# Lower halves of a normalised input: subtracted at the end of the table stage instead of between the halves of the edge lists

### What is the reference?

```python
edge_index = jnp.stack([src, dst])                 # dst is sorted
h = jnp.maximum(_layernorm(x, axis=-1), 0.0)       # this first norm is what the change touches
x = x + _L0_gnn_ref(h, src, dst, ...)              # 2 layers: segment_sum(h[col], row), dense, batch norm
h = jnp.maximum(_layernorm(x, axis=-1), 0.0)
x = x + _L1_gnn_ref(h, src, dst, ...)              # 4 layers
h = jnp.maximum(_layernorm(x, axis=-1), 0.0)
x = x + _L2_gnn_ref(h, edge_index, edge_attr_32, ...)
h = jnp.maximum(_layernorm(x, axis=-1), 0.0)
x = x + _L3_gnn_ref(h, edge_index, ...)            # 2 layers
```

### Which lines change?

The four subtractions leave `first_stage`; the same four instructions stand at the end of VectorE's part of `build_tables`. So that the rows outlive the first stage, `xn` becomes a tensor of the whole program, and the network's buffer `B` is laid over it. To make room, two small tensors of `layer_norm` (`rstd`, `middle`) become local to it, without another change to their use.

```diff
-        xn = sb("xn", [P, NL, D], F32)
+        xn = k.xn[:, :].rearrange("p (n f) -> p n f", f=D)
...
-                def rests(i):
-                    a, b = XQ[i]
-                    dve.wait_ge(hi_ok.h, hi_ok.at(i + 1))
-                    V.scalar_tensor_tensor(k.hs[:, a:b, 1, :], xn[:, a:b, :], 2.0 ** LN_SCALE, k.hs[:, a:b, 0, :],
-                                           ALU.mult, ALU.subtract).then_inc(lo_ok.h, 1)
...
                 windows(0)
-                for i in range(4):
-                    rests(i)
                 windows(1)
...
                 V.tensor_scalar(n_spill[:, :], k.spilled[0:1, 0:1], float(E), None, ALU.mult).then_inc(n_out.h, 1)
+                for a, b in XQ:
+                    V.scalar_tensor_tensor(k.hs[:, a:b, 1, :], k.xn[:, a * D:b * D].rearrange("p (n f) -> p n f", f=D),
+                                           2.0 ** LN_SCALE, k.hs[:, a:b, 0, :], ALU.mult, ALU.subtract)
...
-        k.middle = sb("middle", [NCH, 2, CH], BF16)
...
-        k.rstd = sb("rstd", [NCH, 2, CH], F32)
...
+        k.xn = sb("xn", [P, NL * D], F32)
...
-        k.B, k.C = (big(n) for n in "BC")
+        k.B, k.C = k.xn[:, 0:NP], big("C")
```

More of the change, by code:

```diff
@@ L248, in first_stage @@
         stat_ok, std_ok, inv_ok, y_ok = k.sem("stat_ok"), k.sem("std_ok"), k.sem("inv_ok"), k.sem("y_ok")
-        hi_ok, lo_ok, y_out = k.sem("n_hi"), k.sem("n_lo"), k.sem("y_out")
+        hi_ok, y_out = k.sem("n_hi"), k.sem("y_out")
         e_in, e_pads, e_out = k.sem("e_in"), k.sem("e_pads"), k.sem("e_out")
@@ L583, in first_stage @@
     k.retire(x_in0=16, x_in1=16, x_in2=16, x_in3=32, x_pad=1, x_T=NGRP, x_copied=NGRP, stat_ok=4, std_ok=4, inv_ok=4,
-             y_ok=NL, n_hi=4, n_lo=4, y_out=80, e_in=96, e_pads=2, e_out=32, iotas=3, w_rows=1, firsts_T=2, rows_ok=1,
+             y_ok=NL, n_hi=4, y_out=80, e_in=96, e_pads=2, e_out=32, iotas=3, w_rows=1, firsts_T=2, rows_ok=1,
              offs_ok=NWG, w_count=NWG, chunk_in=16, pair_ok=2, spill_out=32, edge_ok=1, judged=1, seen_ok=3,
@@ L933, in wave @@
         return range(w * WCH, (w + 1) * WCH)
-    with nc.Block() as block:
+    with (nc.sbuf_tensor(f"rstd{k.next()}", [WCH, NW, CH], F32) as rstd,
+          nc.sbuf_tensor(f"halfway{k.next()}", [WCH, NW, CH], BF16) as halfway, nc.Block() as block):
         if edges is not None:
@@ L1011, in _ @@
                 dve.wait_ge(rooted.h, rooted.at(w + 1))
-                root, hi = k.rstd[0:WCH, w, :], k.parts[0:WCH, w, :]
+                root, hi = rstd[0:WCH, w, :], k.parts[0:WCH, w, :]
                 V.reciprocal(root, root).then_inc(inverse.h, 1)
@@ L1018, in _ @@
                 dve.wait_ge(middle.h, middle.at(w + 1))
-                V.tensor_tensor(k.parts[64:64 + WCH, w, :], root, k.middle[0:WCH, w, :], ALU.subtract
+                V.tensor_tensor(k.parts[64:64 + WCH, w, :], root, halfway[0:WCH, w, :], ALU.subtract
                                 ).then_inc(inverse.h, 1)
@@ L1037, in root @@
                 act.wait_ge(var.h, var.at((w + 1) * WCH))
-                A.activation(k.rstd[0:WCH, w, :], k.bank[2 + w][0:WCH, 0:CH], ACT.Sqrt, bias=k.eps[0:WCH, 0:1]
+                A.activation(rstd[0:WCH, w, :], k.bank[2 + w][0:WCH, 0:CH], ACT.Sqrt, bias=k.eps[0:WCH, 0:1]
                              ).then_inc(rooted.h, 1)
@@ L1048, in split @@
                 act.wait_ge(inverse.h, inverse.at(4 * w + 3))
-                A.activation(k.middle[0:WCH, w, :], k.rstd[0:WCH, w, :], ACT.Copy).then_inc(middle.h, 1)
+                A.activation(halfway[0:WCH, w, :], rstd[0:WCH, w, :], ACT.Copy).then_inc(middle.h, 1)
                 act.wait_ge(middle.h, middle.at(w + 1))
-                A.activation(k.parts[32:32 + WCH, w, :], k.middle[0:WCH, w, :], ACT.Copy).then_inc(moved.h, 1)
+                A.activation(k.parts[32:32 + WCH, w, :], halfway[0:WCH, w, :], ACT.Copy).then_inc(moved.h, 1)
             split(0)
```

### Where does the old version spend its time?

One profiled execution on the slowest core, in us unless ns is written; L12 is line 12 of the kernel. 1 busy time (PEld: TensorE's weight loads), 2 busy tenths in 40 slices (PEclk: granted clock), 3 DMA queues, 4 the chain that ended last, 5 costly groups with the idle time before them and its releaser, 6 DMA issues. The chain is left out here.

```text
span 3257.2 us, 44403 instructions
## 1 busy us (share of the span) xinstructions
PE 2946.8 (90%) x18801; PEld 1741.0 (53%) x18801; DVE 1049.0 (32%) x1859; ACT 732.3 (22%) x1173; POOL 1114.2 (34%) x1012
## 2 busy tenths in 40 slices
PE   1799979997899869999999999999899877999998
PEld 1688835553444335555555555554355664555554
DVE  5999922224100261111121111113311383222122
ACT  4799912123100230000000000001100283111000
POOL 5000013330000004653562563564166201563564
PEclk9999989998999989999999999999899997999999
DMA  7244599994466126656656665664566313665665
GB/s 259 55 130 131 161 236 164 172 167 88 122 151 146 37 78 200 181 166 168 179 164 167 181 178 160 172 168 123 144 169 180 89 54 90 178 181 159 175 173 154
DMA packets 768365, 492.60 MB, mean 151 GB/s; under 512 B 362500, under 2 KB 749836, under 8 KB 767568
## 3 DMA queue, kind: packets, MB, share of 16 engines
q1 hardware_dynamic: 705362, 395.76, 50.0%
q0 software_dynamic: 30112, 62.69, 6.9%
q10 hardware_dynamic: 32702, 31.44, 3.2%
HBM read 334.89 MB, written 76.82 MB: 126 GB/s over the span
## 5 line engine op out<-in xcount | busy, mean ns | idle before, releaser
L2168 PE MATMUL acc<-tbuf,hs 128*128 128x448 fp8e4 x8232 | 1610.4, 355 | 34.0 <-DVE B L2339 11.9
L2135 POOL DMA_INDIRECT grow<-hrows,glist x882 | 940.3, 1066 | 807.9 <-PE acc L2193 407.7
L2168 PEld LDWEIGHTS acc<-tbuf,hs 128*128 128x128 f16 x8232 | 801.8, 98 | 772.2 <-issue 64.1
L2304 DVE TENSOR_TENSOR edge_loc<-iota,gdl 128x768 f16<-128x768 bf16 x147 | 140.0, 956 | 778.7 <-PE acc L2193 694.8
L1627 PE MATMUL acc<-tbuf,hs 128*128 128x512 fp8e4 (+1 forms) x1300 | 283.0, 372 | 13.9 <-DMA tbuf<-table 13.9
L711 ACT ACTIVATE stage<-quad 128x784 fp8e4<-128x784 f32 x392 | 289.9, 828 | 8.3 <-PE quad L731 5.4
L731 PE MATMUL quad<-K,S 128*128 128x196 bf16 x1568 | 277.1, 249 | 15.7 <-DVE K L655 10.7
L735 PE MATMUL deg<-K,S 128*128 128x196 bf16 x1568 | 275.9, 247 | 0.0
L1500 PE MATMUL acc<-tbuf,hs 128*128 128x512 fp8e4 (+1 forms) x1300 | 266.8, 369 | 0.7 <-issue 0.7
L2273 ACT ACTIVATE H<-B,vectors 128x448 f32<-128x448 f32 (+2 forms) x56 | 37.4, 668 | 828.9 <-DVE B L2344 637.7
L1500 PEld LDWEIGHTS acc<-tbuf,hs 128*128 128x128 f16 x1300 | 123.5, 98 | 143.9 <-issue 3.5
(11 more groups left out here) (296 smaller groups left out, 1996.8 us busy)
## 6 DMA issues: line engine op xcount, KB each, us to landing
tbuf<-table SPq DMA_DIRECT2D x294, 448.0 KB
tbuf<-table SPq DMA_DIRECT2D x294, 336.0 KB
table<-stage SPq DMA_DIRECT2D x6, 5488.0 KB
grow<-hrows,glist POOLq DMA_INDIRECT x882
hrows<-hs SPq DMA_DIRECT2D x28, 448.0 KB
feat<-in_edge_attr_dram ACTq DMA_DIRECT2D x27, 448.0 KB, 6.9
C<-factors ACTq DMA_DIRECT2D x2, 3136.0 KB, 12.7
table<-stage SPq DMA_DIRECT2D x2, 2744.0 KB
```

Source lines behind the costliest of these rows:

```text
L2135: g.indirect_dma_start(out=grow[:, n % 2, t, :], out_offset=None, in_=k.hrows[l % 2], in_offset=bass.IndirectOffsetOnAxis(k.glist[:, i // ...
L2168: mm = T.matmul(acc(s, h), rows[l % 2][:, g * US + r, part, :], counts[:, (r - lo) * STRIP + h * HALF:(r - lo) * STRIP + (h + 1) * HALF], ...
L2304: V.tensor_tensor(hot[:, n % 2, :, :], k.iota[:, 0:P].unsqueeze(1).to_broadcast([P, GH, P]), k.gdl[:, i // GU, i % GU * GH:(i % GU + 1) * ...
```

### What were the times without the change?

| | before |
|---|---|
| median of 3 runs | 3238.84 us (3234.78 to 3243.38) |
| profiled execution, its own time | 3259.04 us |
| span of the profile | 3257.2 us |
| TensorE busy | 2946.8 us (90% of the span) |
| VectorE busy | 1049.0 us (32%) |
| ScalarE busy | 732.3 us (22%) |
| GpSimd busy | 1114.2 us (34%) |
| mean granted TensorE clock | 0.964 of full speed |

### What happened to the run time?

About level: a run takes 0.25% less time than it did.

| | before | after |
|---|---|---|
| median | 3237.7 us, 10 runs (3231.64 to 3243.38) | 3229.91 us, 10 runs (3223.84 to 3233.23) |
| ratio of the times | | 0.9975, 95% interval 0.9964 to 0.9986 |
| profiled execution, its own time | 3259.04 us | 3232.14 us |
| first product of the network starts | 433.47 us | 426.80 us |

The kernel is 0.25% faster: 3237.7 x 0.0025 = 8.1 us, with the interval from 4.5 to 11.7 us.

What follows compares the result with a forecast made beforehand. Until about 104 us one engine at a time was taken to set the pace, VectorE during the subtractions. The sum was 3238.84 - 6.9 + 0 = 3231.9 us, predicted as 3232 us, range 3226 to 3239 us.

Steps and rivals of the forecast that it cites:

- their 6.9 us: First stage, VectorE: the four subtractions lie on the path before the second half of the edge lists; moving them saves 6.9 us.
- Would the data be there?: First stage: the edge windows lie in SBUF 5 us ahead, so the second half could start at 85.05 us.
- Is the new place free?: End of the table stage: 7.03 us of subtractions are hidden in VectorE's 12.20 us of idle time, adding 0.
- the forecast's strongest way to a slower kernel: End of the table stage: slowed subtractions or VectorE's late arrival return all 6.9 us and some 3 us of delay: 3242 us.
- A reserve that was named too large: End of the table stage: 5.2 us of VectorE's idle time are left after the moved subtractions.
- the sum: Whole kernel: 3238.84 us less 6.9 us in the first stage, plus 0 at the table stage's end, gives 3231.9 us.
- what keeps the block open: End of the table stage: the block can't close before the store of the degrees, issued until 413.21 us, has landed.

### Why was the prediction right?

**The main cause: the four subtractions stood in VectorE's chain ahead of the table stage, and now stand behind a wait that is longer than they are.** It was forecast that their 6.9 us come off the first stage, since the second half of the edge lists waits for nothing but VectorE. After the change the second half starts at 85.68 instead of 91.99 us, and the first product of the network at 426.80 instead of 433.47 us: 6.67 us. With the subtractions put back between the halves and all the rest of the change kept, the second half stood 6.94 us behind their start again, and the kernel took 3236.35 us, 0.9997 of the kernel before (interval 0.9985 to 1.0009).

**The 0.3 us between 6.94 and 6.67.** The first half's last instruction started at 84.67 us after and at 84.04 us before (timeline of 56 to 104 us), 0.63 us later in that execution:

```profile
84.04 1.09 DVE L395 TENSOR_TENSOR loc<-low,dl 128x896 bf16<-128x896 int32 x1
```

With the subtractions put back it started at 84.65 us, so the delay has nothing to do with where they stand. Nor need it come from the layout: in the kernels that leave the subtractions out or make them twice at the end of the table stage, and are the same as the change up to here, it started at 83.64 and 84.26 us. Single executions differ by 1.03 us at this point, so the 6.67 us, a difference of two single traces, is uncertain by something like that; the 6.94 us isn't, as it is read within one. By the end of the table stage a part of the 0.63 us had been made up (398.15 against 404.81 us, 6.66 us).

**Would the data be there?** The forecast read the empty DMA slices from 80 us on as: all windows have landed, 5 us early. The second half then started 1.01 us behind the start of the first half's last instruction (84.67 and 85.68 us), with no wait shown. This step held.

**Is the new place free?** It was forecast that 7.03 us fit into VectorE's 12.20 us of idle time at the end of the table stage. From the last small instruction to the network's first one it takes 12.34 us before, 12.36 us after, and 12.35 us in a kernel that subtracts nothing and fills the halves with zeros from GpSimd; that kernel took 3227.4 us, 0.9976 of before, the ratio of the change. The new place is free. Nor did the subtractions slow down beside the running store of the table, as the forecast's strongest way to a slower kernel had it: they took 7.01 us there against 7.03 us before.

**A reserve that was named too large.** The forecast left 5.2 us of idle time over. The row shows 5.29 us, but not all of it can be used: in a kernel that makes the subtractions twice there, the network began 1.28 us behind VectorE's end, and 7.06 us more of work cost 3.06 us. The usable reserve is 4.0 us. No term of the sum hung on that.

**Whose wait it was.** The forecast named the store of the degrees as what keeps the block open. In the kernel after, that store is issued until 406.53 us. The trace gives the last 2.3 us of SyncE's waiting to the store of the table; the queue's own waits of the kernel after (engine and line, waited for, us in total, times, longest) say:

```profile
SPq L634 <- DMA table<-stage: 2.3, 1, 2.3
```

SyncE waits for both there, and no run separates them. The DMA slices of the kernel after, 403 to 412 us, speak for the table:

```profile
DMA  9999999999999999999999810000000000002100
```

The queues are full until about 408 us, at 227 to 245 GB/s. The last store of the table is 2744 KB and the degrees are 24.5 KB, an estimated 0.1 us at that rate, so nearly all that moved until then was the table. That the degrees hold the block open isn't shown; no term of the sum hung on it. The longest piece of SyncE's own work in the stretch is neither: issuing the store of the single number `n_spill` takes 7.14 us in each of the traces, and why it takes that long isn't shown.

That VectorE isn't the last is shown by the doubled subtractions. That SyncE is the last is read from the trace, where TensorE, ScalarE and GpSimd have their last rows of the stage ahead of 398 us.

**The size.** The forecast was 3231.9 us from a median of 3238.84 us; ten runs give 3229.91 us against 3237.7 us. The 6.67 us of the trace lie inside the measured 4.5 to 11.7 us. Whether the change gives anything beyond the first product can't be told from these runs: the rest would be about 1 us, and the layout alone measured 0.9997 of before, with an interval of 0.9985 to 1.0009 that is wider than that.

**The price of the four instructions** is the same in both places, 7.03 and 7.01 us: 1.75 and 1.74 us for each of the three with 1536 columns, 2.02 and 2.00 us for the one with 1792. The Trainium skill, "VectorE: DVE Perf Modes", section "The perf-mode tier table", has `tensor_tensor` on fp32 in SBUF at its basic rate, 2293 ns for 2048 elements; scaled by elements, an estimate from that page is 1.72 us for 1536. The trace agrees with 1.75 us, though the instruction here is `scalar_tensor_tensor` and one operand is fp16. The Trainium skill, "Perfetto Trace Analysis", section "Optimization Strategy", advises to look within a stage for what the waiting work depends on and to let that start sooner; 6.67 us on an engine that is busy for 32% of the whole span agree with it.

### What carries over to other kernels?

Look in a serial stage for work whose reader comes much later, and for a place ahead of that reader where its engine waits for another one anyway; busy shares of the whole span show neither. The room at the end of a block is the engine's idle time less the time from its own end to the next block (here 5.29 - 1.28 = 4.0 us), and it is quickly measured by doing the moved work twice. With a gain below a half per cent, count it between two landmarks of the trace (here the first product), not by the difference of two spans, and look at each landmark in more than one execution: here the same point of the same instructions moved by up to 1.03 us.

### What did the runs show of the hardware that was not expected?

Single executions differ by more than this change is worth, far behind the stage that it touches. The kernel before took 3231.64 to 3243.38 us in ten timed runs and 3259.04 us in the profiled one. The kernel with the new layout alone has a span of 3234.0 us, 23.2 us below the one shown of before, though its first product is 0.32 us later (433.79 and 433.47 us) and its runs take the same time.

The granted clock that a profile shows for the opening stage doesn't always go with the matmuls in it. These rows are of the kernel before (stretches 60 to 104 us and 104 to 114 us: length, busy time of TensorE, its weight loads, VectorE, ScalarE and GpSimd, granted clock, DMA share, GB/s):

```profile
60.00:104.00 44.00, 4.66 (x36) 3.57 (x36) 33.70 (x62) 22.11 (x42) 9.64 (x7) 1.00 0.20 63
104.00:114.00 10.00, 7.03 (x61) 6.50 (x62) 8.10 (x7) 5.08 (x7) 0.25 (x3) 1.00 0.57 82
```

And of the kernel after, the same stretches, 6 us earlier:

```profile
54.00:98.00 44.00, 6.43 (x42) 4.57 (x42) 31.97 (x89) 25.41 (x47) 11.62 (x11) 0.50 0.32 102
98.00:108.00 10.00, 7.34 (x68) 6.90 (x69) 8.41 (x8) 5.51 (x8) 0.00 (x0) 0.73 0.56 82
```

The first says 1.00 throughout, the second 0.50 and 0.73; yet the first products of the table take 0.37 us in both and then 0.25 us in both. In the kernel after the two go together: the products take 0.37 us until 103.26 us, with 0.50 (1.2 GHz) granted from 100 to 103.3 us, and 0.25 us behind that, with 0.99 (2.4 GHz) from 103.3 to 108 us; the clock rose after these products had begun at 100.34 us. In the kernel before they take 0.37 us until 110.22 us under a granted clock of 1.00, so there it is the record that doesn't fit.

Of the ten timed runs after, four have a mean clock of 0.952 to 0.954 and take 3229.36 to 3232.15 us, and six have 0.966 to 0.968 and take 3223.84 to 3233.23 us. The profiled run is one of the four. An estimate from its trace: with 0.70 granted from 0 to 54 us, and 0.50 and 0.73 in the two stretches above, the opening lowers the mean by (0.30 x 54 + 0.50 x 44 + 0.27 x 10) / 3229.9 = 0.013. So most of the difference between the two groups can be the record of the opening alone, and these runs show no clear loss of time with it.
